# One gathered block becomes dense, groups move to every 6.2 slots, and a quarter's two one-hot tables go into two slots

**Profile.** How to read it: one execution, slowest core, us unless ns; L and a number is a source line. 1 busy time by engine, 2 the same in 40 slices (tenths; PEclk the granted TensorE clock), 3 DMA queues, 4 the chain that set the end, 5 groups by cost and what they waited for, 6 DMA issues and landing times.

```text
span 1150.2 us, 31217 instructions
## 1 busy us (share of the span) xinstructions
PE 928.0 (81%) x13028; PEld 813.0 (71%) x13028; DVE 722.5 (63%) x1531; ACT 473.2 (41%) x1339; POOL 723.7 (63%) x683
## 2 busy tenths in 40 slices
PE   3366630488898998998998989989979989998893
PEld 2355530377787787887887878878868878887782
DVE  8999999634455664665566555546646655666333
ACT  6799966323233333333333333333323333333211
POOL 4300000577777777777777777777777777777730
PEclk9975555589999999999999999999999999999997
DMA  9100007554555555555555555556555555555530
GB/s 316 41 2 2 1 2 258 169 145 140 158 150 156 164 165 154 148 164 165 155 162 161 153 148 164 167 144 169 163 155 158 162 165 153 159 164 161 147 108 20
DMA packets 70166, 162.13 MB, mean 141 GB/s; under 512 B 12518, under 2 KB 38180, under 8 KB 70020
## 3 DMA queue, kind: packets, MB, share of 16 engines
q0 software_dynamic: 42192, 129.41, 40.1%
q1 hardware_dynamic: 27828, 30.67, 8.0%
HBM read 144.00 MB, written 16.03 MB: 139 GB/s over the span
## 4 chain that ended last, share of the span: by engine, by line
POOL 55%; issue 19%; DVE 13%; PE 9%; DMA 3%; ACT 0%; POOLq 0%; DVEq 0%; ACTq 0%
POOL y_rows L681 55%; PE g_ps L814 4%; DVE hi_hot L329 4%; DVE lo_hot L338 3%; DVE xs L420 2%; DMA y_rows<-y_parts,idx_tab 2%; PE emb_ps L852 2%; PE grp_ps L776 1%; DVE yp L406 1%; PE win_ps L795 1%; DMA yp<-in_spans_dram,widx 1%; DVE yp L305 1%; PE hist_ps L510 1%; DMA y_parts<-yp 0%; DVE yp L412 0%
## 5 line engine op out<-in xcount | busy, mean ns | idle before, releaser
L681 POOL DMA_INDIRECT y_rows<-y_parts,idx_tab x648 | 699.6, 1080 | 202.4 <-issue 195.0
L814 PE MATMUL g_ps<-yp,counts 128*128 128x256 bf16 (+1 forms) x4263 | 558.5, 277 | 0.0
L710 ACT CAST counts<-win_ps 128x392 f16<-128x392 f32 x464 | 224.4, 485 | 585.9 <-PE win_ps L795 581.8
L814 PEld LDWEIGHTS g_ps<-yp,counts 128*128 128x128 f16 x4263 | 398.2, 99 | 50.4
L795 PE MATMUL win_ps<-key_hot,lo_hot 128*128 128x98 f16 x1856 | 164.1, 212 | 49.2 <-DVE lo_hot L924 47.6
L924 DVE TENSOR_TENSOR key_hot<-iota_h,pairs 128x1568 f16<-128x1568 f16 x116 | 113.1, 975 | 138.8 <-PE win_ps L795 130.8
L776 PE MATMUL grp_ps<-hot,y_rows 128*128 128x48 bf16 x3888 | 116.1, 186 | 77.0 <-DMA y_rows<-y_parts,idx_tab 76.8
L795 PEld LDWEIGHTS win_ps<-key_hot,lo_hot 128*128 128x128 f16 x1856 | 126.9, 100 | 69.5 <-DVE lo_hot L924 48.9
L776 PEld LDWEIGHTS grp_ps<-hot,y_rows 128*128 128x128 bf16 x3888 | 109.5, 97 | 92.6 <-DMA y_rows<-y_parts,idx_tab 91.1
L924 DVE TENSOR_TENSOR lo_hot<-iota_h,pairs 128x2048 f16<-128x2048 f16 x116 | 141.4, 1219 | 0.0
L445 ACT ACTIVATE yp<-iota_b,half_lo 128x128 bf16<-128x128 bf16 x416 | 122.3, 406 | 0.8 <-PE step_ps L510 0.8
(11 more groups left out here) (123 smaller groups left out, 678.8 us busy)
## 6 DMA issues: line engine op xcount, KB each, us to landing
y_rows<-y_parts,idx_tab POOLq DMA_INDIRECT x648
y_parts<-yp SPq DMA_DIRECT2D x6, 1344.0 KB, 5.1
xs<-in_x_dram SPq DMA_DIRECT2D x1, 6144.0 KB
xb<-in_x_dram SPq DMA_DIRECT2D x48, 128.0 KB
out_dram<-o_sb SPq DMA_DIRECT2D x48, 128.0 KB, 2.9
src_i<-in_src_t_dram SPq DMA_DIRECT2D x1, 784.0 KB, 4.7
y_parts<-yp SPq DMA_DIRECT2D x1, 768.0 KB, 4.3
y_parts<-yp SPq DMA_DIRECT2D x1, 576.0 KB, 5.5
```

Of the source, the lines that this page charges most:

```text
L681: nc.gpsimd.indirect_dma_start(out=y_rows[:, g % RING, t, :], out_offset=None, in_=y_dram[:, :], in_offset=bass.IndirectOffsetOnAxis(ap=id ...
L710: nc.scalar.copy(counts[:, c % 2, :, i * WN:(i + 1) * WN], win_ps[:, i % 2, 0:KEYS].rearrange("p (d s) -> p s d", s=BLOCKS)).then_inc(s_cn ...
L814: last = nc.tensor.matmul(g_ps[:, c % 2, 0:n], counts[:, c % 2, s, :], yp_1[:, s, m * D:m * D + n], start=(s == 0 and m == PARTS - 1), sto ...
```

**Old kernel.**

| | us |
|---|---|
| median of 3 runs | 1150.34 |
| lowest, highest | 1149.87, 1152.71 |
| the profiled execution | 1152.09 |
| its span, first to last instruction | 1150.2 |
| first stage, to the end of the first `place_hots` | about 206 |
| gathers, first start to last end | 209.04 to 1105.75 |
| last result on DVE | 1142.4 |

**Task.**

```python
out_deg = maximum(segment_sum(ones, src), 1.0)
t1  = feat @ W1
msg = t1[src] + feat[src] * feat[dst] @ W2
msg = msg / (sqrt(out_deg[src]) * sqrt(out_deg[dst]))[:, None]
agg = segment_sum(msg, dst)
embed = where(in_cnt > 0, t1 + agg, 0) + b
embed = leaky_relu(embed); embed = embed / max(norm(embed), 1e-12)
out = layernorm(x + embed)
```

**Change tried.** One block goes from the gathered to the dense ones: 19 gathered, 30 dense. So there are 77 groups in place of 81, `WINDOWS` is 480, `PRODUCTS` 496 and `ALL` 522. Group g stands in slot `17 + g * 62 // 10`; the last one is in slot 488. The last ends stand as they did to the end of the products (dense block at `PRODUCTS`, gathered one 8 slots later).

`place_hots` is cut in two calls: `key_hot` in slot a+1, and `lo_hot` in slot a+2. Each waits for the windows of the slots before it: the key table for window a, the low table for window a+1.

```diff
-GATHER_BLOCKS = 20
-FIRST_SLOT = 16
-SLOTS_A_GROUP = (57, 10)
+GATHER_BLOCKS = 19
+FIRST_SLOT = 17
+SLOTS_A_GROUP = (62, 10)
...
-                    def place_hots(Q):
+                    def place_hots(Q, k):
+
 
                         dve.wait_ge(s_pairs, Q + 1)
-                        if Q >= 2:
-                            dve.wait_ge(s_win, (Q - 1) * WQ)
-                        for k, cols, hots in ((0, LKEYS, key_hot), (1, P, lo_hot)):
-                            last = nc.vector.tensor_tensor(
...
-                        last.then_inc(s_lo, 1)
+                        cols, hots = ((LKEYS, key_hot), (P, lo_hot))[k]
+                        last = nc.vector.tensor_tensor(
...
+                        if k == 1:
+                            last.then_inc(s_lo, 1)
...
-                    place_hots(0)
+                    place_hots(0, 0)
+                    place_hots(0, 1)
...
-                            if u % WQ == 2 and u // WQ + 1 < BD * QUARTERS:
-                                place_hots(u // WQ + 1)
+
+                            if 1 <= u % WQ <= 2 and u // WQ + 1 < BD * QUARTERS:
+                                dve.wait_ge(s_win, u)
+                                place_hots(u // WQ + 1, u % WQ - 1)
```

More of the change, by code:

```diff
@@ L916, in move_on @@
                         nc.vector.memset(cnt[0:1, j % 2, keep:], 0.0).then_inc(s_near, 1)
-                    def place_hots(Q):
+                    def place_hots(Q, k):
                         dve.wait_ge(s_pairs, Q + 1)
-                        if Q >= 2:
-                            dve.wait_ge(s_win, (Q - 1) * WQ)
-                        for k, cols, hots in ((0, LKEYS, key_hot), (1, P, lo_hot)):
-                            last = nc.vector.tensor_tensor(
[L925 to L929, removed]
-                        last.then_inc(s_lo, 1)
+                        cols, hots = ((LKEYS, key_hot), (P, lo_hot))[k]
+                        last = nc.vector.tensor_tensor(
+                            hots[:, Q % 2, :, :].rearrange("p t (c two) -> p t c two", two=2),
+                            iota_h[:, 0:cols].rearrange("p (c two) -> p c two", two=2).unsqueeze(1)
+                            .to_broadcast([P, QT, cols // 2, 2]),
+                            pairs[:, Q % 2, k, :, :].unsqueeze(2).to_broadcast([P, QT, cols // 2, 2]),
+                            ALU.is_equal)
+                        if k == 1:
+                            last.then_inc(s_lo, 1)
                     def sums(n):
```

**Outcome.** Change in run time: -3.5%.

The changed kernel takes 1111.53 us (median of 5, 1105.97 to 1112.60), before it is 1150.34: a ratio of 0.9652, 95% interval 0.9632 to 0.9673. The forecast was 1123 in a range of 1103 to 1140. So the direction and the range were right, but the gain is 39 us where 27 were forecast. The profiled execution, the shortest of the five, took 1105.97 us.

The account below looks back on a forecast made before the run. POOL's chain of gathers was taken as the bound: 1152.1 (profile) - 39.9 for fewer gathers - 0.5 for fewer `hot` tables + 13 for the split = 1124.7, less 1.8 from profile to median: 1123 us, range 1103 to 1140.

Parts of the forecast that it names:

- POOL's chain sets the time: Gathers issued one after the other on POOL bound the kernel; the change is worth how much earlier POOL ends.
- Four groups fewer: On POOL: 32 gathers fewer at 1.246 us each take 39.9 us off the chain.
- PE takes the additional block under its waits: PE's work grows by 13 us, covered by its 76.8 us of waits for rows; some 37 stay.
- POOL loses 13 us: Tables in two slots: gathers' delays by the tables rise from 65.9 to 79 us for 120 quarters.
- 21 us of the rest: Gathers' excess behind DVE instructions other than the two tables, `hot` included, expected unchanged by the split.
- The scale of 1.14: Factor from measured 0.57 against reckoned 0.50 us a quarter, tables back to back; it raised 0.58 to 0.66.
- L - d - 0.13: Reckoned loss of a gather that starts d after a table of length L; 0.13 is 0.946 less 0.815.
- the three figures: Reckoned table cost a quarter: 0.50 us back to back, 0.43 at 1.17 us apart, 0.69 further apart.
- The rule about a gather and the DVE instruction it starts under: On POOL: a gather starting while a one-hot runs on DVE ends 0.81 to 0.82 us after that one-hot's end.
- Late one-hots: Rival: `residual`'s waits for ACT, now between the tables, make `lo_hot` late and PE the bound: 1162 us; chance 0.05.
- The delays are not the one-hots': Rival: the 87 us belong to the gathers and shrink with their number; POOL gains 44, 1106 us; chance 0.06.
- PE's lag into the tail: Rival: PE is 5 to 10 us behind when the last rows land, 1128 to 1133 us; chance 0.08.

Follow-up runs that it names:

- blocks alone: Kernel before with only the new constants (19 gathered blocks, first slot 17, new group slots), both tables left in one slot: 1119.96 us, 0.9696 of before.
- The run with `hot` ahead of the tables: New constants without the split, each group's one-hot held back and made between the next tables' wait and the key table: 1108.23 us, 0.9622 of before.
- the run with all apart: Changed kernel with the key table one slot earlier, so all quarters have their tables two slots apart: 1108.26 us, 0.9602 of before.
- tables a slot later: Changed kernel with both tables back to back in slot a+3, behind window a+2: 1104.89 us, 0.9591 of before.
- one slot behind PE: Changed kernel with both tables back to back in slot a+2, still waiting for PE's window a+1: 1103.29 us, 0.9575 of before.

**Why the prediction was right, and where it was off.**

*POOL's chain sets the time: right.* In the profiled executions the last gather moved by 48.9 us and the time by 46.1; in the ten profiles with uncut tables the span ends 45.0 to 48.9 us after the last gather's start.

*Four groups fewer: right.* The blocks alone move the last gather by 31.7 us, which is 39.9 less the 8 us by which this run's excess is above that of before. *PE takes the additional block under its waits: right*; these went from 76.8 to 44.5 with the blocks alone.

*The term that failed: "POOL loses 13 us" by the split, with 21 us of the rest kept as they were.* Forecast were 79 us of tables and 21 of the rest, measured 68.8 and 9.4 (`hot` 4.0, rest 5.4). This is 22 us, less some 2 by which PE was behind at the end: the gap of 19 between the forecast for the profiled execution (1124.7) and its 1105.97. Between the medians the gap is 11.5 us (1123 and 1111.53), since that execution was the shortest; in the changed kernel run again, with a profile 1 us above its median, tables and rest are 71.7 and 9.6, still 19 below the forecast. Made on its own, the split gains some 6 us. There are three faults in it.

1. The rest was held fixed, though the argument for the tables ("a gather delayed by `key_hot` puts the next start" behind the low table) says where the next gather lands: under whatever follows. The rows showed it, 625.41 under `hot`. The run with `hot` ahead of the tables shows it without a split.
2. The scale of 1.14 was put on the reckoned 0.58 a quarter. Unscaled, 0.58 x 120 is 69, as measured, but that is luck. By the rule as it is written (L - d - 0.13) the three figures come out at 0.55, 0.48 and 0.76; the 0.50, 0.43 and 0.69 of the text follow from 0.18 in place of 0.13. With 0.13 the scale is 1.04 and the unscaled sum some 76 us. And tables apart, reckoned at 0.69, have 0.57 in the run with all apart.
3. Spacing alone was taken as what sets a table's cost. With both tables in one slot a quarter costs 0.57 to 0.59 ahead of PE, but 0.48 and 0.49 behind it; behind PE and in two slots it costs 0.53 to 0.60. So the wait for PE counts at least as much as the spacing. Why the gathers meet the tables better behind PE stays open.

*The rule about a gather and the DVE instruction it starts under: right in nearly every row, wrong for trains.* With uncut tables all lengthened gathers but two (of 166 to 221 in each profile) end 0.76 to 0.87 us after a DVE instruction's end. But that need not be the instruction the gather started under. The 13.49 us above show a gather that doesn't get in between short ones that follow without a gap, and the longest gather of the kernel before, 2.99 us, is one more: it was under way before `key_hot` began, and came out only behind `lo_hot`. So "a gather already under way when a one-hot starts is not lengthened" is shown only for gathers that began while DVE was idle.

```profile
660.18 2.99 POOL L681 DMA_INDIRECT y_rows<-y_parts,idx_tab  x1 [0.30 <-issue]
```

```profile
660.23 0.17 DVE L916 MEMSET cnt<- 1x128 f32 x1
660.32 0.90 DVE L924 TENSOR_TENSOR key_hot<-iota_h,pairs 128x1568 f16<-128x1568 f16 x1
661.15 1.20 DVE L924 TENSOR_TENSOR lo_hot<-iota_h,pairs 128x2048 f16<-128x2048 f16 x1
```

*The rivals.* Late one-hots: did not happen; the wait of `residual` for ACT went from 53.5 to 0.8 us, by the reason given, and even tables a slot later leave PE enough waits. "The delays are not the one-hots'": refuted, by the cut tables in the kernel before (86.6 us fall to 44.9). The Trainium skill, "SBUF — State Buffer", section "Who interferes with whom", has both a probe in which `tensor_tensor` did not hold up GpSimd's DMAs and the rule that a DVE instruction with two inputs from SBUF contends with GpSimd's reads. The trace agrees with the rule: in the kernel before, all 22 gathers that began under the `emb` instruction of L977 (both inputs in SBUF, over 0.2 us of it left) were lengthened, and none of the 21 under L947, L950 and L975, which are of the same operation and shape but have one input in PSUM. PE's lag into the tail: a little of it. In the profiled execution PE's last group comes 7.0 us after the last gather's start, 4.7 before, and it does not wait for its rows:

```profile
1053.02 1.37 PE L776 MATMUL grp_ps<-hot,y_rows 128*128 128x48 bf16 x48
...
1062.80 1.37 PE L776 MATMUL grp_ps<-hot,y_rows 128*128 128x48 bf16 x48
```

**What to carry to other kernels.**

When a queue of gathers bounds the time, look at the spread of one gather's duration before its count: 648 gathers at 0.946 us with 87 us on top named the second lever, and cutting the DVE instructions that cause it into quarters gave 3.4% of the time beyond the change (0.9311 against 0.9652). A delay on a periodic queue also moves the next start, so whatever follows the delaying instruction must be in the sum. An engine that is kept behind another has gaps, and these can be worth more than the lead (one slot behind PE against blocks only: 0.9575 against 0.9696).

**What the runs showed of the hardware.**

A gather that begins while a DVE one-hot runs (`tensor_tensor` with both inputs in SBUF) ends 0.81 to 0.83 us after the end of a DVE instruction in nearly all of the rows (178 of the 180 lengthened before). One that begins while DVE is idle is not held by what comes 0.15 to 0.8 us later: none of 73 before was lengthened. The tables themselves take much the same time (`key_hot` 898 to 1050 ns before, median 976), so no sign of a hold the other way was seen.

It is not enough that DVE is busy; where the inputs lie counts. In the ten profiles with uncut tables, `scalar_tensor_tensor` of 128x256 f32 lengthened 90 of the 91 gathers that began under it with both inputs in SBUF (`emb<-emb`), and none of 202 with one input in PSUM (`uv<-g_ps`, `emb<-emb_ps`). A third one, `ysum<-emb,inv,xb`, has both in SBUF too and lengthened 30 of 58; why not all stays open. Two inputs are not needed either: the copy of L913 (`gT<-gT`, 128x864 f32) lengthened 4 of the 5 gathers that began under it in the kernel before. All these counts are of gathers with over 0.2 us of the DVE instruction left.

Not expected was the train: at 0.34 and 0.41 us an instruction and with no gap, 40 table pieces and a `hot` held one gather for 13.49 us. Tables of full length, also back to back, mostly let a gather in between them: in the kernel before `lo_hot` starts 0.89 us after `key_hot` in 112 quarters of 116. In two, at 350 and 660 us, it starts 0.83 us after, and there a gather was held until `lo_hot` was over. Whether this difference of 0.06 us is what matters was not tried.
